# The region numbers, the transpose of the maxima and the key gather on VectorE

## The diff under test

`keys` on VectorE is split. `chosen` holds its waits and the two register loads, and stays where `keys` stood, behind the maxima. The two copies of the keys, which end in `kd_ready`, come after the transpose of the maxima instead of ahead of it. The number of instructions, their shapes and the other engines' programs stay as they were.

```diff
-            def keys(p, m, kind):
-
-                slot = m % RING
+            def chosen(p, m, kind):
+
                 if live(m - RING, kind) and not (kind == "last" and m >= STEPS):
                     v.wait_ge(S["st_full"], (p * STEPS + m - RING + 1) * 2)
                     settled(v)
                 gather_ready(v, p, m)
-                for k, region in enumerate(regions(v, regs, m, 0, 2)):
+                return regions(v, regs, m, 0, 2)
+
+            def keys(m, picked):
+
+                slot = m % RING
+                for k, region in enumerate(picked):
                     j = v.tensor_copy(kg[slot][0:NP3, :, k, :],
                                       ks[place(m)[0]][0:NP3, :, bass.ds(region, 1), :].rearrange("p g o t -> p g (o t)"))
                 j.then_inc(S["kd_ready"], 1)
...
                 if live(h + AHEAD, kind):
-                    keys(p, h + AHEAD, kind)
+                    picked = chosen(p, h + AHEAD, kind)
                 if live(h, kind):
                     v.wait_ge(S["mx_ready"], T + 1)
                     settled(v)
                     v.transpose(tr[h % 2][:], mx[h % 2][:]).then_inc(S["tr_ready"], 1)
+                if live(h + AHEAD, kind):
+                    keys(h + AHEAD, picked)
...
-                    keys(0, m, "lead")
+                    keys(m, chosen(0, m, "lead"))
```

## The program it belongs to

```python
def _L0_conv_ref(x, W, b):                    # 3-bit activations, 1-bit weights
    xq = _quantize_active(x, 3)
    wq = _quantize_weight(W, 1)
    return lax.conv_general_dilated(xq, wq, (1, 1), 'SAME', dimension_numbers=('NHWC', 'HWIO', 'NHWC')) + b

def bilevel_routing_attn(x, wqkv, bqkv, wo, bo):
    q, k, v = jnp.split(x @ wqkv + bqkv, 3, axis=-1)
    qr, kr, vr = (to_regions(q), to_regions(k), to_regions(v))     # (B, 49, 64, C)
    logits = jnp.einsum('brc,bsc->brs', qr.mean(2), kr.mean(2))
    _, idx = jax.lax.top_k(logits, 4)
    kg, vg = ...                                                   # the 4 chosen regions' keys and values
    scores = jnp.einsum('brqhd,brkhd->brhqk', qh, kh) * scale      # 8 heads, 64 queries, 256 keys
    attn = jax.nn.softmax(scores, axis=-1)
    out = jnp.einsum('brhqk,brkhd->brqhd', attn, vh)
    ...
    return out @ wo + bo

x = _L0_conv_ref(x, L0_conv_W, L0_conv_b)                          # (32, 56, 56, 64)
x = x + bilevel_routing_attn(layernorm(x, ln1_g, ln1_b), wqkv, bqkv, wo, bo)
x = x + mlp(layernorm(x, ln2_g, ln2_b), w1, bm1, w2, bm2)
```

## Baseline

| | |
|---|---|
| time, median of 3 runs | 5325.53 us (5316.54 to 5348.36) |
| profiled execution: time, span | 5347.15 us, 5345.3 us |
| granted clock, mean | 0.939 |
| PE, PEld busy | 4539.0 us (85%), 3141.5 us (59%) |
| DVE busy | 3450.0 us (65%), 7969 instructions |
| ACT busy | 3255.1 us (61%) |
| POOL busy | 2752.0 us (51%) |
| chain that ended last, by engine | PE 51%, DMA 16%, ACT 9%, DVE 7%, issue 6%, DVEq 4% |
| chain, single lines | PE L988 11%, DMA max_d<-tr 11%, PE L1002 8%, PE L1019 8%, DVEq L223 3%, DVE mx L724 3% |

### One profiled run, no edit

How to read it: one execution, slowest core, us unless ns; L and a number is a source line. 1 busy time by engine, 2 the same in 40 slices (tenths; PEclk the granted TensorE clock), 3 DMA queues, 4 the chain that set the end, 5 groups by cost and what they waited for, 6 DMA issues and landing times.

```text
span 5345.3 us, 207378 instructions
## 1 busy us (share of the span) xinstructions
PE 4539.0 (85%) x68754; PEld 3141.5 (59%) x68754; DVE 3450.0 (65%) x7969; ACT 3255.1 (61%) x6282; POOL 2752.0 (51%) x9656
## 2 busy tenths in 40 slices
PE   2388888988889898888988889898888988889888
PEld 1165565655656565665656656565665656666564
DVE  2266666766667666666766767566666766667675
ACT  1156656666665766656665665656666575666656
POOL 1245555554555645555564555545555464555563
PEclk9589999999999999999999999999999999999999
DMA  1334343333423343343333433343343333334311
GB/s 55 97 96 107 78 109 83 101 88 93 110 72 107 83 106 98 87 113 75 98 86 95 113 79 104 78 105 95 85 120 73 107 80 102 102 78 112 85 36 33
DMA packets 626836, 484.61 MB, mean 91 GB/s; under 512 B 483792, under 2 KB 613968, under 8 KB 615536
## 3 DMA queue, kind: packets, MB, share of 16 engines
q10 hardware_dynamic: 335360, 205.62, 17.3%
q1 hardware_dynamic: 290416, 265.73, 16.9%
HBM read 262.38 MB, written 208.73 MB: 88 GB/s over the span
## 4 chain that ended last, share of the span: by engine, by line
PE 51%; DMA 16%; ACT 9%; DVE 7%; issue 6%; DVEq 4%; ACTq 3%; SPq 2%; POOL 2%; POOLq 0%
PE ps L988 11%; DMA max_d<-tr 11%; PE ps L1002 8%; PE ps L1019 8%; PE ps L881 4%; PE ps L938 4%; DMA xin<-in_x 4%; DVEq L223 3%; ACTq L237 3%; DVE mx L724 3%; ACT hid L813 3%; PE ps L901 2%; ACT pt L832 2%; ACT L199 2%; PE ps L974 2%
## 5 line engine op out<-in xcount | busy, mean ns | idle before, releaser
L724 DVE TENSOR_REDUCE mx<-ps 128x4 f32<-128x1024 f32 x1568 | 1921.1, 1225 | 1482.2 <-PE ps L988 1134.3
L832 ACT ACTIVATE pt<-ps 128x512 f32<-128x512 f32 x3136 | 1692.4, 592 | 758.7 <-PE ps L1002 722.9
L506 POOL COPY vg<-vs 64x64 f32 x6272 | 1528.6, 244 | 786.2 <-POOL kg L490 585.8
L490 POOL CAST kg<-ks 96x128 fp32r x3136 | 855.4, 297 | 1309.7 <-PE ps L1002 986.8
L988 PE MATMUL ps<-kg,qm 96*128 96x256 f32 x6272 | 1312.6, 333 | 243.9 <-DVE mx L724 132.6
L988 PEld LDWEIGHTS ps<-kg,qm 96*128 96x128 f32 x6272 | 924.0, 197 | 881.0 <-issue 756.0
L1002 PE MATMUL ps<-qm,kg 97*128 97x256 f32 x6272 | 1096.7, 297 | 198.0 <-ACT pt L832 141.7
L1002 PEld LDWEIGHTS ps<-qm,kg 97*128 97x128 f32 x6272 | 909.9, 199 | 264.0 <-issue 152.9
L1019 PE MATMUL ps<-pt,vg 128*32 128x64 f32 x50176 | 1064.5, 227 | 0.0
L1019 PEld LDWEIGHTS ps<-pt,vg 128*32 128x32 f32 x50176 | 804.9, 113 | 220.1 <-issue 23.7
L643 DVE CAST kg<-ks 96x128 fp32r x3136 | 637.0, 246 | 97.1 <-issue 93.7
(11 more groups left out here) (109 smaller groups left out, 3864.5 us busy)
## 6 DMA issues: line engine op xcount, KB each, us to landing
qk_d<-stg SPq DMA_DIRECT2D x224, 448.0 KB
qm<-qk_d ACTq DMA_DIRECT2D x1792, 42.0 KB
ks<-qk_d ACTq DMA_DIRECT2D x96, 784.0 KB, 6.3
vs<-v_d ACTq DMA_DIRECT2D x64, 784.0 KB, 7.3
xin<-in_x SPq DMA_DIRECT2D x119, 224.0 KB, 2.9
xi_d<-xi SPq DMA_DIRECT2D x112, 224.0 KB
qk_d<-stg SPq DMA_DIRECT2D x112, 224.0 KB
max_d<-tr SPq DMA_DIRECT2D x1568, 2.0 KB
```

The costliest lines, as they stand in the source:

```text
L490: j = pool.tensor_copy(kg[slot][0:NP3, :, 2 + k, :], ks[place(m)[0]][0:NP3, :, bass.ds(region, 1), :].rearrange("p g o t -> p g (o t)"))
L506: j = pool.tensor_copy(dst.rearrange("p j (e x) -> p j e x", e=2)[:, :, :, 0:HD], vs[place(m)[0]][rows, bass.ds(region, 1), :].rearrange(" ...
L724: v.tensor_reduce(mx[h % 2][:].rearrange("p (g j e) -> p g j e", g=2, j=2)[:, :, :, 0], ps[:, 0:2, :].rearrange("p g (j k) -> p g j k", j= ...
L832: act.activation(pt[m % 2][:, c], ps[:, 2 + c, :], ACT.Exp, scale=float(HD) ** -0.5).then_inc(S["pt_ready"], 1)
```

## On the chip

The kernel now needs 0.61% more time.

The changed kernel took 5365.26 us (median of 18 runs, 5338.06 to 5381.28) against 5326.55 us (18 runs, 5312.59 to 5350.57) for the kernel before. The ratio is 1.0061, with a 95% interval of 1.0045 to 1.0077. So the change costs 0.6%: 0.0061 x 5326.55 = 32 us. The profiled execution of the changed kernel took 5380.37 us, with a span of 5378.6 us.

What follows compares the result with a forecast made beforehand. The prediction took TensorE to bound most steps; 27 us gained on the row's DRAM trip against 34 us lost on TensorE's waits for the maxima gave +7 us, so 5333 us, with a range of 5280 to 5380 us.

Steps and rivals of the forecast that it cites:

- within 1%: Whole kernel: the changed time stays within 1% of the kernel before; chance 0.75.
- TensorE bounds most steps: All steps: TensorE, 85% busy against 65% of VectorE, is the bound, and VectorE usually waits for the scores before its maxima.
- The transpose starts 0.16 us earlier: VectorE behind the maxima: the transpose waits 0.04 us for their result and starts at about 1.27 us in place of 1.43.
- The next work starts 0.13 us later: VectorE behind transpose and key copies: copies start at 1.39 us, the next work at about 1.68 in place of 1.55.
- The row's trip through DRAM gives 27 us: The trip holds up the maxima 170 times for 347.3 us; 0.16 us off each is 27 us gained.
- The late maxima cost 34 us at 264 places: TensorE waits for the maxima 264 times, 132.6 us; 0.13 us more for each, where VectorE was late already, loses 34 us.
- Elsewhere the shift falls into idle time: Outside the row's trip and TensorE's waits for the maxima, the shift of VectorE's work is absorbed by idle time.
- The copies are for two steps ahead, so a later end holds nobody: VectorE's key copies serve the step two ahead, so their later end should make no engine wait.
- The register loads run under the maxima: VectorE's register loads stay ahead of transpose and copies and run while the maxima are still going.

## Looking back

### Why the prediction held in time and missed in place

The forecast was 5333 us, +7 us, within 1% either way. The measured change is +32 us (0.61%), inside the range and clear of noise. So "within 1%" was right, and the sum behind it was too low by 25 us. The +7 us was the difference of two terms, 27 us gained and 34 us lost, and neither came as priced. The range held because all effects were small, not because the sum was right.

**The main cause of the outcome.** The change put the transpose directly behind the maxima, and the key copies behind the transpose. VectorE now has to wait for the maxima's result with nothing to do: ahead of the transposes it stood idle for 247.5 us in place of 2.9, 0.16 us a step. With the overlap that is lost, VectorE's next work starts about 0.2 us later (in the steps compared 1.78 us behind the start of the maxima, before 1.55). In most of the 1568 steps nearly all of that falls into slack. In the 112 steps in which VectorE copies two hidden tiles of the MLP out of PSUM it doesn't: TensorE's w1 matmuls wait for the first copy, and ScalarE's Gelu for them. TensorE's wait for this copy grew from 128.9 to 154.6 us, 111 times 0.23 us. With the new order in these 112 steps alone the kernel lost 0.46%; with the old order put back in them alone the loss fell from 0.61% to 0.19%. With one of the two key copies left ahead of the transpose, the idle time was 19.6 us and the loss 0.09%, not told from zero.

**How the late copy becomes time is known in part.** Some of it is waiting, and some is slower matmuls: in the profiled executions TensorE was idle for 14.4 us more and busy for 18.9 us more with the same matmuls, and the mean granted clock fell from 0.939 to 0.933. With one extra matmul in TensorE's gap the clock was above that of the kernel before (0.943 against 0.936), and the changed kernel was still 0.42% slower; but that matmul has a cost of its own, so the share of the clock stays open. The prediction put the clock at nothing, without a reason.

**"TensorE bounds most steps":** right. It stayed at 85% busy, and its part of the chain is 53%.

**"The transpose starts 0.16 us earlier":** mis-sized. In the step compared it started 0.06 us earlier, at 1.37 us in place of the forecast 1.27, and over all steps 0.09 us earlier by the median. The wait for a result was taken as 0.04 us, from two instructions of which the second waits for the first. Here the transpose starts 0.14 to 0.15 us behind the maxima's end as drawn. The chain shows what lies in it: 0.03 us, then the queue's semaphore instruction that stands between this wait and the transpose (L195, 0.02 us), then 0.09 us until the transpose starts. The pair of the forecast has no such instruction between. That this instruction is the whole difference is argued from the rows and was not tried.

**"The next work starts 0.13 us later":** mis-sized by the same 0.10 us; it is 0.23 in that step.

**"The row's trip through DRAM gives 27 us":** the maxima's wait for it fell by more, from 347.3 to 277.9 us. But with the new order in the 112 MLP steps alone it fell as well, to 281.0 us, and with only a delay put behind the transpose, which stayed where it was, to 218.0 us. It falls without an earlier transpose, so its fall isn't the gain that was forecast.

**"The late maxima cost 34 us at 264 places":** too much. TensorE's wait for them rose by 4.6 us (132.6 to 137.2), while VectorE's own wait for the scores ahead of the maxima fell from 1134.3 to 923.7 us: most of the shift went into that slack.

**"Elsewhere the shift falls into idle time":** this is the step that failed. Of all that VectorE does, only the maxima were asked who waits for them. What stands behind them in VectorE's order was delayed as well, and one of those outputs, the first hidden copy, had TensorE waiting for it in 111 of 112 cases already. 111 x 0.23 us = 26 us. That this is close to the 25 us by which the sum was short is partly luck, as the gain and the loss of the sum came otherwise too, and TensorE's idle time in all rose by 14.4 us only.

**"The copies are for two steps ahead, so a later end holds nobody":** right as far as was seen. TensorE's wait for VectorE's key copies hardly changed (72.1 to 72.4 us, nearly all of it one long wait), and with one of the two copies still late no loss could be told. A delay behind the transpose with the copies at their old time costs as much as the change (0.59% against 0.61%).

**"The register loads run under the maxima":** right. With them still there, the kernel with one copy ahead has its transpose at 1.37 us and no loss that can be told.

The Trainium skill has two places on this wait. Perfetto Trace Analysis, section "Per-engine timelines", says that an instruction's end in a trace is the acknowledgement of its writes, that the next may start to fetch before it, and that the semaphore is seen only after it. This trace agrees: copies that don't wait for the maxima begin 0.09 us before the maxima's drawn end, and the transpose, which waits for the semaphore, 0.14 us behind it. VectorE: DVE Perf Modes, section "The DRAIN you can't avoid", says of eight copies in a row that a semaphore behind each costs nothing extra. That isn't to be carried over to this pair: the transpose waits for the result of the maxima just ahead of it, and this puts it 0.23 us behind the point where the copies started that did not wait (1.37 against 1.14 us). Here the measurement decides.

### What to carry to other kernels

An independent instruction between a producer and its consumer on the same engine isn't in the way, it pays for the wait. Before it is moved, give the gap that opens its own price, from a pair in the same trace with the same instructions between wait and consumer. Then go through everything that the engine does behind that point, and ask of each output who waits for it and how often: a group with a wait at nearly every occurrence (here 111 of 112) hands every delay on to the engine that waits, even if it stands in only 7% of the steps. One short instruction was enough to cover most of the wait: with half of the moved work behind the transpose, the loss of 0.09% couldn't be told from zero. And when a wait has grown, look at the busy time and the clock of the engine that waits as well: here its idle time grew by 14.4 us, less than the one wait, and its busy time by 18.9 us.

### What the runs showed of the hardware that was not expected

The same-engine wait costs more than its gap. Idle time of 0.16 us a step shows as such in the page. Another 0.09 us is overlap with the tail of the instruction ahead, which no group of the page lists as a wait; it shows only as 115 us more of busy time for VectorE, with the same instructions.

The granted clock follows small changes in TensorE's gaps. With VectorE's work behind the transpose about 0.2 us later, in all steps or in the 112 MLP steps alone, the mean clock over all runs was lower by 0.005 to 0.007; one extra matmul (0.54 us in the step looked at) in the gap of each of the 112 steps brought it to 0.943 in the changed kernel and 0.941 in the kernel before, where the runs of before had 0.936. Neither kernel became faster than the kernel before, but the matmul itself kept TensorE busy for some 17 us more than it took off the wait, so what the clock is worth here isn't shown. TensorE: Matmul & The Clock Gate of the Trainium skill, section "Part 1: The HAM clock gate", has the clock follow how busy TensorE was lately; these runs agree in direction.
